# A hybrid transformer block on one core: both feed-forwards issue the same operations in another order

### What does this kernel compute?

```python
x = L0_attn_a_x                                      # (4, 1024, 256) float32
x = x + attention(layernorm(x), ...)                 # 16 heads of 16, window of +-32
x = x + ffn(layernorm(x), w_gate, w_up, w_down)      # first feed-forward
x = x + s4_block(layernorm(x), ...)                  # long convolution, gelu, gated projection
x = x + ffn(layernorm(x), w_gate, w_up, w_down)      # second feed-forward, the same weights

def fp4_quant_dequant(x):                            # blocks of 16 along the last dim
    scale = max(max(abs(block)) / 6, 1e-12)
    return _GRID[searchsorted(_MID, abs(block / scale))] * sign(block) * scale
def ffn(x, w_gate, w_up, w_down):                    # 256 -> 704 -> 256
    h = silu(q(x) @ q(w_gate).T) * (q(x) @ q(w_up).T)
    return q(h) @ q(w_down).T                        # q = fp4_quant_dequant
```

### What does the change do?

Nothing is computed differently, and the buffers are the same. The stages of a chunk or tile are moved to other steps and to other places within a step:

- DVE, first: resid(k-4), h(k), scales(j), quant(j-1), sp_low(k-5), stats(j+2), stats for the spread (k-4). Second: resid(k-4), y_low(j+3), gating (j+2), h(k), scales(j), quant(j-1), stats(j+2).
- ACT: silu(k), [second: y_high(j+3), tanh(j+2)], high(j-2), norm(j+1), [first: spread (k-5)], low(j-2), abs(j).
- POOL: scale(j), unit(j-1), rstd(j+2), [first: rstd for the spread (k-4)].
- PE: first as before; second: gate(k), transpose of y(j+3), z(j+2), the rest as before.

The loops begin one or two steps earlier and some end one later. The diff, cut to its changed lines and the lines next to them:

```diff
--- before.py
+++ after.py
...
             for f in range(2):
-                for k in range(-AHEAD, NT + 4):
+                for k in range(-AHEAD - 2, NT + 4):
                     c = f * WSTEPS + k + AHEAD
-                    if 0 <= k + AHEAD < NT:
-                        m = f * NT + k + AHEAD
+                    if -AHEAD <= k < NT:
+                        pool_scale(c)
+                    if -AHEAD <= k - 1 < NT:
+                        pool_unit(c - 1)
+                    if 0 <= k + AHEAD + 2 < NT:
+                        m = f * NT + k + AHEAD + 2
                         pool_rstd(m, 2 + m % 2, "f_aggr", "f_rstd", step)
...
                         pool_rstd(k - 4, 4 + k % 2, "sp_aggr", "sp_rstd", step)
-                    if -AHEAD <= k - 1 < NT:
-                        pool_scale(c - 1)
-                        pool_unit(c - 1)
 
...
 
-            for k in range(-AHEAD, NT + 4):
+            for k in range(-AHEAD - 1, NT + 5):
                 act_feed(0, k)
-                if 0 <= k - 4 < NT:
-                    n = k - 4
-                    act.wait_ge(s["sp_rstd"], n + 1)
-                    if n >= 2:
-                        act.wait_ge(s["sp_low"], n - 1)
-                        act.wait_ge(s[f"x_spread{n % 2}"], 128 * (n // 2))
-                    act.activation(sp_xn[n % 2][:], x[:, n, :], ACT.Identity, bias=nbias[:, 4 + n % 2, :],
-                                   scale=rstd[:, 4 + n % 2, :]).then_inc(s["sp_norm"], 1)
-                    act.wait_ge(s["sp_norm"], n + 1)
-                    act.activation(sp_xh[n % 2][:, 0, :], sp_xn[n % 2][:], ACT.Copy).then_inc(s["sp_high"], 1)
 
...
 
-            for k in range(-AHEAD - 2, NT + 4):
+            for k in range(-AHEAD - 3, NT + 2):
                 act_feed(1, k)
...
             c = f * WSTEPS + k + AHEAD
-            if -AHEAD <= k - 3 < NT:
-                act_low(c - 3)
-            if 0 <= k + AHEAD < NT:
-                act_norm(f * NT + k + AHEAD)
             if 0 <= k < NT:
                 act_silu(f * NT + k)
+            if f == 1 and 0 <= k + AHEAD + 3 < NT:
+                act_y_high(k + AHEAD + 3)
             if f == 1 and 0 <= k + AHEAD + 2 < NT:
-                act_y_high(k + AHEAD + 2)
-            if f == 1 and 0 <= k + AHEAD + 1 < NT:
-                act_gate(k + AHEAD + 1)
-            if -AHEAD <= k - 1 < NT:
-                act_abs(c - 1)
+                act_gate(k + AHEAD + 2)
             if -AHEAD <= k - 2 < NT:
                 act_high(c - 2)
+            if 0 <= k + AHEAD + 1 < NT:
+                act_norm(f * NT + k + AHEAD + 1)
+            if f == 0 and 0 <= k - 5 < NT:
+                act_spread(k - 5)
+            if -AHEAD <= k - 2 < NT:
+                act_low(c - 2)
+            if -AHEAD <= k < NT:
+                act_abs(c)
+
+        def act_spread(n):
+            act.wait_ge(s["sp_rstd"], n + 1)
+            if n >= 2:
+                act.wait_ge(s["sp_low"], n - 1)
+                act.wait_ge(s[f"x_spread{n % 2}"], 128 * (n // 2))
+            act.activation(sp_xn[n % 2][:], x[:, n, :], ACT.Identity, bias=nbias[:, 4 + n % 2, :],
+                           scale=rstd[:, 4 + n % 2, :]).then_inc(s["sp_norm"], 1)
+            act.wait_ge(s["sp_norm"], n + 1)
+            act.activation(sp_xh[n % 2][:, 0, :], sp_xn[n % 2][:], ACT.Copy).then_inc(s["sp_high"], 1)
 
...
 
-            for k in range(-AHEAD, NT + 4):
+            for k in range(-AHEAD - 2, NT + 5):
                 c = k + AHEAD
...
                     dve_resid(k - 4)
-                    dve_stats(k - 4, 4 + k % 2, "sp_aggr", ("f_res", k - 3))
-                if k + AHEAD < NT:
-                    dve_stats(k + AHEAD, 2 + k % 2, "f_aggr", ("a_res", k + AHEAD + 1))
                 if 0 <= k < NT:
                     dve_h(k)
+                if -AHEAD <= k < NT:
+                    dve_scales(c)
                 if -AHEAD <= k - 1 < NT:
                     dve_quant(c - 1)
-                if 0 <= k - 4 < NT:
-                    n = k - 4
+                if 0 <= k - 5 < NT:
+                    n = k - 5
                     dve.wait_ge(s["sp_high"], n + 1)
...
                                       ).then_inc(s["sp_low"], 1)
-                if k < NT:
-                    dve_scales(c)
+                if 0 <= k + AHEAD + 2 < NT:
+                    m = k + AHEAD + 2
+                    dve_stats(m, 2 + m % 2, "f_aggr", ("a_res", m + 1))
+                if 0 <= k - 4 < NT:
+                    dve_stats(k - 4, 4 + k % 2, "sp_aggr", ("f_res", k - 3))
 
...
 
-            for k in range(-AHEAD - 2, NT + 4):
+            for k in range(-AHEAD - 3, NT + 4):
                 c = WSTEPS + k + AHEAD
...
                     dve_resid(NT + k - 4)
-                if 0 <= k + AHEAD < NT:
-                    dve_stats(NT + k + AHEAD, 2 + k % 2, "f_aggr", ("gate_res", k + AHEAD + 1))
-                n = k + AHEAD + 2
+                n = k + AHEAD + 3
                 if 0 <= n < NT:
...
                                       ).then_inc(s["y_low"], 1)
-                n = k + AHEAD + 1
+                n = k + AHEAD + 2
                 if 0 <= n < NT:
...
                     dve_h(NT + k)
+                if -AHEAD <= k < NT:
+                    dve_scales(c)
                 if -AHEAD <= k - 1 < NT:
                     dve_quant(c - 1)
-                if -AHEAD <= k < NT:
-                    dve_scales(c)
+                n = k + AHEAD + 2
+                if 0 <= n < NT:
+                    dve_stats(NT + n, 2 + n % 2, "f_aggr", ("gate_res", n + 1))
 
...
 
-            for k in range(-AHEAD - 2, NT + 3):
+            for k in range(-AHEAD - 3, NT + 3):
                 c = WSTEPS + k + AHEAD
...
                     pe_gate(NT + k)
-                n = k + AHEAD + 2
+                n = k + AHEAD + 3
                 if 0 <= n < NT:
...
                     ins.then_inc(s["y_turned"], 1)
-                n = k + AHEAD + 1
+                n = k + AHEAD + 2
                 if 0 <= n < NT:
```

### What does the profiler show before the change?

The page is one execution under the profiler, slowest core; times in us unless marked ns, Lnnn a source line. Parts: engine busy times, 40 slices in busy tenths (PEclk is TensorE's granted clock), DMA queues, the critical chain, the costliest instruction groups (busy, mean ns, idle before and its releaser), DMA issues.

```text
span 1818.5 us, 39737 instructions
## 1 busy us (share of the span) xinstructions
PE 1401.7 (77%) x16498; PEld 988.9 (54%) x16564; DVE 1035.1 (57%) x1907; ACT 680.5 (37%) x1258; POOL 496.2 (27%) x720
## 2 busy tenths in 40 slices
PE   1576877778869786847666667599999987888888
PEld 1344555445545554524444445399999834555555
DVE  1865666576555655556566656433333356777675
ACT  0143344343334444434444444322122234444444
POOL 3011111111111210045554555300000035444544
PEclk9986566675665656578999999755555569999999
DMA  5134141414141414100111001144444300000000
GB/s 151 47 74 82 33 92 37 87 45 79 35 85 28 92 51 63 24 1 25 49 24 24 22 21 27 37 140 138 139 141 139 86 1 10 12 12 15 13 12 24
DMA packets 107610, 100.74 MB, mean 55 GB/s; under 512 B 34212, under 2 KB 90789, under 8 KB 107432
## 3 DMA queue, kind: packets, MB, share of 16 engines
q1 hardware_dynamic: 107432, 98.20, 22.2%
HBM read 71.25 MB, written 18.51 MB: 49 GB/s over the span
## 4 chain that ended last, share of the span: by engine, by line
PE 38%; DVE 32%; issue 12%; POOL 10%; ACT 7%; SPq 1%; DMA 1%; ACTq 0%; POOLq 0%; DVEq 0%
PE banks L1374 15%; DVE f_sc L1037 4%; DVE f_val L1049 4%; PE banks L1255 4%; POOL f_val L485 3%; PE banks L1186 3%; POOL rstd L441 3%; DVE f_sc L1040 3%; DVE stats L780 3%; PE banks L208 2%; ACT banks L672 2%; PE banks L209 2%; PE banks L210 2%; PE banks L1236 2%; PE banks L1291 2%
## 5 line engine op out<-in xcount | busy, mean ns | idle before, releaser
L436 POOL TENSOR_SCALAR rstd<-mv 128x1 f32<-128x1 f32 x128 | 30.8, 240 | 939.1 <-DVE mv L786 937.2
L1374 PE MATMUL banks<-s_x,s_t 128*128 128x64 bf16 (+7 forms) x4096 | 268.1, 237 | 11.8 <-DMA s_x<-sp_xh 11.8
L1374 PEld LDWEIGHTS banks<-s_x,s_t 128*128 128x128 bf16 x4096 | 268.0, 119 | 12.0 <-issue 12.0
L208 PE MATMUL banks<-w_gate_up,f_wT 128*128 128x512 bf16 (+1 forms) x509 | 164.6, 323 | 95.8 <-ACT f_val L650 95.5
L498 POOL TENSOR_TENSOR f_val<-f_val,f_sc 128x960 f32<-128x960 f32 (+2 forms) x72 | 119.5, 1660 | 227.6 <-DVE f_val L1052 227.6
L1073 DVE COPY s_t<-s_t 64x2176 bf16<-64x2176 bf16 x112 | 80.3, 720 | 163.6 <-DMA s_t<-kern_rev 163.4
L209 PE MATMUL banks<-w_gate_up,f_wT 128*128 128x192 bf16 (+1 forms) x512 | 166.5, 325 | 0.7 <-issue 0.7
L210 PE MATMUL banks<-w_gate_up,f_wT 128*128 128x192 bf16 (+1 forms) x512 | 165.9, 324 | 0.0
L577 ACT ACTIVATE probsT<-banks 96x512 f32<-96x512 f32 x128 | 75.8, 592 | 236.3 <-PE banks L1186 236.2
L813 DVE TENSOR_REDUCE rowmax<-banks 128x4 f32<-128x384 f32 x128 | 70.5, 551 | 137.3 <-PE banks L1220 135.2
L664 ACT ACTIVATE f_val<-x,nbias,rstd 128x256 f32<-128x256 f32 x64 | 38.4, 600 | 251.6 <-POOL nbias L443 251.6
(11 more groups left out here) (230 smaller groups left out, 2921.8 us busy)
## 6 DMA issues: line engine op xcount, KB each, us to landing
s_t<-kern_rev SPq DMA_DIRECT2D x256, 140.0 KB, 2.7
v_win<-v_rows SPq DMA_DIRECT2D x32, 408.0 KB, 3.6
qk_rows<-qk_hilo SPq DMA_DIRECT2D x64, 128.0 KB, 1.9
s_x<-sp_xh SPq DMA_DIRECT2D x256, 32.0 KB, 1.9
q_stack<-qk_rows SPq DMA_DIRECT2D x48, 128.0 KB, 4.4
k_stack<-qk_rows SPq DMA_DIRECT2D x48, 128.0 KB, 7.1
v_rows<-v_tok SPq DMA_DIRECT2D x32, 136.0 KB, 1.8
x<-in_x SPq DMA_DIRECT2D x8, 512.0 KB, 6.9
```

Source lines behind the costliest of these rows:

```text
L208: pe.matmul(o, lhs[0], rhs[0], start=start, stop=False)
L1374: ins = pe.matmul(bank[:, :, :, i0:TPB], T[g % RING][:, h % G, u:u + P], Xv[:, :, :, j0:j0 + CPT * (TPB - i0) - 1:CPT, h], start=(w == 0), ...
```

### What were the times without the change?

| | us |
|---|---|
| median of 3 runs | 1812.2 (1803.5 to 1819.4) |
| the profiled execution, as a run | 1820.1 |
| its span on the core | 1818.5 |
| attention, until the last tile's statistics | 0 to 774 |
| first feed-forward | 774 to 1179 |
| convolution | 1179 to 1447 |
| second feed-forward | 1447 to 1818 |

### What did the forecast say?

The first feed-forward was taken as bound by a chain passing between engines, the second by one PE nearly fills. Terms -123.4 - 6 - 35.2 + 3 = -161.6 gave 1658.5 us as a run, 1651 for the median; range 1635 to 1694.

### Faster or slower?

| | before | after |
|---|---|---|
| median of 3 runs, us | 1812.2 (1803.5 to 1819.4) | 1640.4 (1640.1 to 1646.3) |
| the profiled execution, as a run | 1820.1 | 1646.3 |
| its span | 1818.5 | 1644.7 |

The ratio is 0.907 (0.899 to 0.914): 9.3% faster. The forecast was 1651 with a range of 1635 to 1694.

What follows compares the result with a forecast made beforehand.

Steps and rivals of the forecast that it cites:

- A step of the first: 7.4: First feed-forward: a steady step falls from 11.93 to 7.4 us, three loops at 7.1 plus 0.3 for their closeness.
- the loop over Abs: First feed-forward: the new order's own loop of quant, Abs, silu, h, scales and quant takes 7.1 us.
- L1040's 0.45 us: First feed-forward: DVE's L1040 takes 0.64 us behind POOL's operation, 0.19 with POOL idle, so 0.45 us a step goes.
- sp_low beside POOL: First feed-forward: by the skill's rule sp_low loses up to 0.45 us behind POOL's L487; over 27 steps 12 us or 0.
- quant beside POOL's scale: Rival, chance 0.04, both feed-forwards: quant is held to the end of POOL's scale, starting 1.9 us later; 1753 us.
- Start of the first: -6: First feed-forward's four opening steps: with rstd ahead they fall from 4.84 to near 3 us each, saving 6 us.
- the circle: First feed-forward before: scale, Abs, quant, scales, residual, statistics, rstd and next scale strung together, 11.93 us a step; the change cuts it.
- End of the first: 0: First feed-forward's end (turn, down, residual, last spread): same serial path, the later spread delays nothing, cost 0.
- The second's loop over the residual: 9.6: Second feed-forward: PE's y transpose waits for the residual, now behind the statistics; loop 9.48, step taken as 9.6 us.
- Start of the second: +3: Second feed-forward's start: one more y tile projected before the first gate at clock 0.50 costs 3 us, between 0 and 6.
- long step: Rival, chance 0.11: the first feed-forward keeps a step of 8.5 us or more, as equal loops share engines; about 1695 us.
- lower clock: Rival, chance 0.02: denser feed-forwards are granted TensorE clock 0.50, making PE's steps 14.2 and 18.8 us; about 2116 us.

Runs made afterwards that it cites:

- fewer_down: Changed kernel without one of the three products of the down projection in the first feed-forward: 1644.4 us in one run, step 7.03.
- all_pool: Changed kernel with the second's residual between quant's passes and POOL issuing half the DMAs of the first's last six tiles: 1622.5 us, 0.895.
- stats_behind: Changed kernel with DVE's statistics of the second feed-forward behind the next step's residual: 1634.3 us, 0.902, step 9.20.
- resid_between: Changed kernel with the second feed-forward's residual between the two passes of quant: 1626.9 us, 0.900, step 8.99.
- first_only: Kernel before with the new order in the first feed-forward alone: 1682.9 us, ratio 0.929, steps 7.13 and 10.72.
- tail_split: Changed kernel with half of the spread's DMAs of the first feed-forward's last six tiles issued by ACT instead of SP: 1636.5 us, 0.907.
- all: Changed kernel with the second's residual between quant's passes and ACT issuing half the DMAs of the first's last six tiles: 1624.4 us, 0.898.
- short_lead: Changed kernel with statistics and rstd of the first feed-forward one tile less ahead: 1787.0 us in one run, step 12.8.
- second_only: Kernel before with the new order in the second feed-forward alone: 1773.9 us, ratio 0.981, steps 11.93 and 9.73.

### Why was the prediction right, and where it failed?

- **A step of the first: 7.4, measured 7.14.** The loops and their lengths were right (PE's 7.12 of the earlier trace rows, the loop over Abs, by fewer_down 7.03, and DVE's own work, about 6.9 instead of 7.08); the 0.3 I added for their closeness was not needed. Thirty-one steps cost 219.9 us, not 227.4.
- **L1040's 0.45 us: right.** L1046 took 0.19 in the steps of the first feed-forward and of the second, and nothing of it was lost. The prediction allowed for POOL's rstd operations beside it; they ran beside it in 22 steps of the first, and it took 0.19 there too.
- **sp_low beside POOL: nothing lost.** It ran 904.51 to 904.93 while POOL's L488 ran 904.38 to 904.82, in 0.42 us. L488 was running at its start in 26 of 32 steps, and none took longer than 0.47; without a POOL operation beside it, it takes 0.43. The Trainium skill's rule (SBUF — State Buffer, "Who interferes with whom"), weighed in the prediction, would have it wait for L488's end; these rows don't bear that out.
- **quant beside POOL's scale: not held.** L1055 started 902.30 and took 1.09, with L486 running from 902.47; L1058 took 1.16, as L1049 did before.
- **Start of the first: -6, measured -8.4** (-6.1 by `dve_h`). Right: rstd ahead takes the circle out of the opening steps of the earlier trace rows.
- **End of the first: 0, measured +8.7. This step failed.** "The later spread delays nothing there, as nothing else is left to run" looked at the engines' work alone. SP's queue was the thing left to run. The prediction counted SP per step (4.94 us for eight issues in a step of 7) and found room. But once the steps are over, a tile's work takes less than its issue, before as after: what is new is that five tiles (27 to 31) are still to be spread behind the last chunk's `pool_unit` instead of three, at 5.1 us each, with ACT's norms at 1023.28, 1028.62 and 1033.73 (5.34 and 5.11 apart). From that `pool_unit` to the convolution this cost 8.2 us; the last chunk itself came 6.5 us sooner, so that by h(31) the end lost 1.6 only. That the price is the issue, all_pool showed.
- **The second's loop over the residual: 9.6, measured 9.73, its three terms 5.71 - 0.74 + 0.60 = 5.57 (measured 5.66), 0.51 (0.54) and 3.4 (3.53).** The best-founded step, by the earlier trace rows. The end of that loop was named loosely: I had the last 3.4 set by PE's narrow matmuls; in the trace h follows projection, tanh (L562) and gating (L768, L771), which happen to be as long. stats_behind and resid_between show that the loop decides: less in it, a shorter step. From k = 1 to 3, 8.1 to 8.4 instead of 9.0. "Below 9.4 PE forbids" was wrong: PE ran a step of 8.99 in resid_between, busy 130.00 of 130 us. The 9.42 was the step less its two longest waits, and whatever else kept PE waiting was counted as work.
- **Start of the second: +3, measured -6.7 (-6.1 by `dve_h`). The sign was wrong.** I charged one more projection of y at a granted clock of 0.50 and gave the better overlap little. Scales of chunks 1 to 3 before, and why they are far apart, then the same chunks after:

```profile
1465.51 0.41 DVE L1037 TENSOR_REDUCE f_sc<-f_val 128x16 f32<-128x256 f32 x1
...
1471.38 0.41 DVE L1037 TENSOR_REDUCE f_sc<-f_val 128x16 f32<-128x256 f32 x1
...
1475.32 0.42 DVE L760 TENSOR_TENSOR s_yT<-banks,s_yT 128x256 bf16<-128x256 f32 x1 [2.27 <-ACT s_yT L553]
...
1477.68 0.41 DVE L1037 TENSOR_REDUCE f_sc<-f_val 128x16 f32<-128x256 f32 x1
```

```profile
1329.55 0.41 DVE L1043 TENSOR_REDUCE f_sc<-f_val 128x16 f32<-128x256 f32 x1
...
1332.01 0.43 DVE L763 TENSOR_TENSOR s_yT<-banks,s_yT 128x256 bf16<-128x256 f32 x1 [0.27 <-ACT s_yT L556]
...
1333.14 0.41 DVE L1043 TENSOR_REDUCE f_sc<-f_val 128x16 f32<-128x256 f32 x1
...
1337.61 0.41 DVE L1043 TENSOR_REDUCE f_sc<-f_val 128x16 f32<-128x256 f32 x1
```

  The opening steps were strung into the same circle as the first's, 5.9 and 6.3 us, and take 3.6 and 4.5 after: DVE's wait for y_high goes from 2.27 to 0.27, since y_high no longer stands behind a norm that waits for rstd. I had used this very argument for the first feed-forward, from the earlier trace rows, and not looked for it in the second.

  A rival reason is the clock: it rose to 1.00 some 33 us after the convolution's end in before and 7 us in after (windows of 2 us). But first_only, with the old order there, had it after 8 us (and 0.50 again for 10 us from some 18 us on) and needed 37.3 us to its first h, where before needed 37.5; so the old order hardly gains from an early rise. With the new order it matters: 31.4 us to the first h where the clock rose after 7 us (after, tail_split, resid_between, all), 32.9 after 12 (stats_behind, short_lead, fewer_down), 34.4 after 17 (second_only). By these runs, one profile each, 3.1 of the 6.1 us are there with the later rise too, and the other 3.0 go with the early one. So the low clock has a price of the size that the prediction charged; what it missed is the gain of the order.
- **The rivals.** The second gave 1.9%, by second_only, not nothing. No long step, no held quant, no lower clock in the feed-forwards.

That the sum came so near is in part luck, as the errors are of both signs: -7.5 and -2.4 in the first, +8.7 at its end, -9.7 at the second's start, +0.7 and +2.7 behind it, and -4.8 in attention, whose code is the same (all and all_pool, alike up to the first feed-forward's end, reached chunk 4's scales at 772.6 and 782.3). Together 12.2 us below the 1658.5 expected of the profiled run, with 1646.3 measured. The median came out 10.6 below 1651.

### What carries over to other kernels?

- In hand-ordered queues, an instruction that waits for something late stops all behind it, even if nobody needs its result soon. Draw the circle over queue places as well as over data; to cut it, both the distance (produce earlier) and the place (stand behind what is needed first) had to be right here. The distance alone left a step of 11.1, the places with one tile less distance 12.8; together 7.1.
- When steps get shorter, count the issuing of DMAs as work, above all behind the last step: a queue that kept up within a step becomes the end's bound when a stage is moved one step later.
- Apply a mechanism found in one stage to each stage with the same code, start and end included, and measure stretches by a mark that the change doesn't move.

### What was not expected of the hardware?

- Issuing a DMA of the spread took SP 10.73 / 17 = 0.63 us at the end of the first feed-forward in after, ACT 2.71 / 4 = 0.68 in tail_split, POOL 2.07 / 4 = 0.52 in all_pool.
- DVE's sp_low, both inputs in SBUF, took 1.86 us once in all_pool, against 0.42 in the other steps:

```profile
1010.75 1.86 DVE L755 TENSOR_TENSOR sp_xh<-sp_xn,sp_xh 128x256 bf16<-128x256 f32 x1 [1.99 <-ACT sp_xh L566]
...
1010.92 1.40 POOL L512 TENSOR_TENSOR f_val<-f_val,f_sc 128x704 f32<-128x704 f32 x1
```

  It ended at 1012.61, 0.29 us behind POOL's L512 on two SBUF inputs, and it had started while POOL was still issuing DMAs (1008.68 to 1010.91). By the Trainium skill's rule named above, the later of two such operations is held until the earlier is through; sp_low's end fits that, but its record begins 0.17 us ahead of L512's, so the row doesn't settle it. Neither of POOL's two activities held it elsewhere: beside the issuing alone sp_low took 0.43 in the four steps that followed, and 0.41 to 0.42 in 28 steps of before with POOL's L498 starting 0.23 us behind it. What held it stays open.
- After the convolution the granted clock stayed at 0.50, 1.2 GHz, for 7 to 33 us before it rose to 1.00, and for 8 and 33 us with the same convolution ahead and the same order of the second feed-forward behind (first_only and before, one profile each). What decides that isn't settled here.
